# Six blocks of nodes move from dense aggregation to gathered tails in the first of three graph aggregations

## What was changed

In the first aggregation the number of dense blocks goes from 50 to 44 and that of tails from 48 to 54. Tails are no longer laid out one to a step with a pause: 11 of the 43 steps that take tails take two, both from the sparse end, the other 32 take one. The helper work for each finished tile (take, settle, finish, the small products) gets a third place in such steps. In the second aggregation 20 blocks instead of 14 are built late, in six bunches of four visits a step, and their stores and first uses are placed by the step in which the last visit falls. A third buffer for u is added. The number of products of the second and third aggregations does not change. The diff, cut to its core:

```diff
--- before.py
+++ after.py
@@ -32,10 +32,10 @@
 EPS = 1e-5
 SLOPE = 0.01
 BANK = 512
-STEPS = (50, 64, 64)
+STEPS = (44, 64, 64)
 GROUPS = STEPS[0]
 HEAD = GROUPS * P
-TAIL_EDGE = 283264
+TAIL_EDGE = 265472
 RING = (5, 3, 4)
 ONES = (5, 3, 3)
 HOTS = 3
...
@@ -53,14 +53,13 @@
 BUILD_BANKS = (0, 1, 5)
 LATE_BANKS = (4, 5)
 LATE_FROM = 4
-LATE_SPOTS = (10, 34, 58, 82)
+LATE_SPOTS = (6, 22, 38, 54, 70, 84)
 LATE_TURN = 94
 LATE_RUN = 16
 LATE_RUNS = P // LATE_RUN
 LATE_BUFS = 2
 FIRST_DUE = 150
 EMPTY = 9
-PAUSE = 25
 LATE = 2
 
 ALU = mybir.AluOpType
...
@@ -202,7 +201,12 @@
     gathered_to, so_far, tail_order, sub_order = [], [0] * max(RING), [], []
     for nth in range(3):
         firsts = list(range(STEPS[nth] - GROUPS, tails))
-        tail_order.append(firsts if nth else [i for pair in zip(firsts[tails // 2 - 1::-1], firsts[tails // 2:]) for i in pair])
+        if nth == 0:
+            twos = tails - (GROUPS - 1)
+            two_at = [1 + int((k + 0.3) * (GROUPS - 1) / twos) for k in range(twos)]
+            ones, pairs = iter(range(tails - 2 * twos)[::-1]), iter(range(tails - 2 * twos, tails))
+            tails_first = [[]] + [[next(pairs), next(pairs)] if s in two_at else [next(ones)] for s in range(1, GROUPS)]
+        tail_order.append(firsts if nth else [i for here in tails_first for i in here])
         sub_order.append([u for i in tail_order[nth] for u in subs_of[i]])
         for m, u in enumerate(sub_order[nth], subs_before[nth]):
             so_far[m % RING[nth]] += subs[u][2]
...
@@ -218,33 +221,39 @@
         v = w - starts_at[GROUPS]
         return LATE_FROM + v // per_step, LATE_SPOTS[v % per_step // LATE_AT_ONCE]
 
-    late_from = LATE_FROM + steps_each + 2
-    built_in = [{}, dict(zip(range(late_from, late_from + steps_each * (STEPS[1] - GROUPS), steps_each), range(GROUPS, STEPS[1]))), {}]
-    assert max(built_in[1]) < STEPS[1] - 1
     run_of = [(unit_nodes[q][0] - HEAD) // LATE_RUN for q in range(len(units))]
     last_of_run = [max(q for q in range(len(units)) if run_of[q] == n) for n in range((STEPS[1] - GROUPS) * LATE_RUNS)]
     late_stores = len(last_of_run)
+    store_at = [s + (e > tiles // 2) for s, e in [spot_of(visits_to[q] - 1) for q in last_of_run]]
+    built_in = [{}, {store_at[(b + 1) * LATE_RUNS - 1] + 2: GROUPS + b for b in range(STEPS[1] - GROUPS)}, {}]
+    assert len(built_in[1]) == STEPS[1] - GROUPS and max(built_in[1]) < STEPS[1] - 1
 
     def stored_runs(b, n):
 
         return 16 * (GROUPS // 2 + (n + LATE_BUFS - 1 - b) // LATE_BUFS)
 
-    due_at, tail_at, dense_at, order, rank_at, places = [], [], [], [], [], []
+    due_at, tail_at, dense_at, order, rank_at, places, places_to = [], [], [], [], [], [], []
     for nth in range(3):
         steps = STEPS[nth]
         before_sub = [sum(n * max(1.0, 18 / tail_visits[i]) for i, _, n in subs[first_sub[nth]:u]) for u in range(n_subs)]
         due_at.append([int(FIRST_DUE + (steps * tiles - 8 - FIRST_DUE) * before_sub[u] / before_sub[-1]) for u in range(n_subs)])
-        ends_at = {due_at[nth][subs_of[i][-1]] // tiles if nth else e + 1 + (e >= PAUSE - 1): i for e, i in enumerate(tail_order[nth])}
-        assert len(ends_at) == tails_of[nth] and min(ends_at) >= (2 if nth else 1) and max(ends_at) < steps
-        tail_at.append([ends_at.get(s) for s in range(steps)])
+        if nth == 0:
+            tail_at.append(tails_first)
+        else:
+            ends_at = {due_at[nth][subs_of[i][-1]] // tiles: i for e, i in enumerate(tail_order[nth])}
+            assert len(ends_at) == tails_of[nth] and min(ends_at) >= 2 and max(ends_at) < steps
+            tail_at.append([[ends_at[s]] if s in ends_at else [] for s in range(steps)])
         if nth == 0:
             dense_at.append(list(range(steps)))
         else:
             kept = iter(dense_at[-1][:-3:-1] + dense_at[-1][:-2])
             dense_at.append([built_in[nth][s] if s in built_in[nth] else next(kept) for s in range(steps)])
-        places.append(2 * steps + EMPTY)
-        pairs = [(dense_at[nth][s], None if tail_at[nth][s] is None else GROUPS + tail_at[nth][s]) for s in range(steps)]
-        tile_at = [t for pair in pairs for t in (pair if nth else pair[::-1])]
+        tails_here = [[GROUPS + i for i in here] or [None] for here in tail_at[nth]]
+        here_of = [[d] + a if nth else a + [d] for d, a in zip(dense_at[nth], tails_here)]
+        places_to.append([int(a) for a in np.cumsum([len(here) for here in here_of])])
+        places.append(places_to[nth][-1] + EMPTY)
+        assert len(here_of[-1]) == len(here_of[-2]) == 2
+        tile_at = [t for here in here_of for t in here]
         tile_at[-2:-2] = [None] * EMPTY
         order.append([t for t in tile_at if t is not None])
         rank_at.append([None if t is None else order[nth].index(t) for t in tile_at])
...
@@ -573,7 +581,11 @@
 
         def ticks_of(nth, s):
 
-            return range(2 * s, 2 * s + 2 if s < STEPS[nth] - 1 else places[nth])
+            first = places_to[nth][s - 2] + 2 if s >= 2 else 2 * s
+            return range(first, (places_to[nth][s - 1] if s else 0) + 2 if s < STEPS[nth] - 1 else places[nth])
+
+        last_first = ticks_of(0, GROUPS - 1)[0]
+        assert [j for s in range(GROUPS) for j in ticks_of(0, s)] == list(range(places[0]))
 
         def unit_bank(q):
 
...
@@ -614,26 +626,33 @@
         take_before, settle_before, finish_before = {}, {}, {}
         for g in range(1, GROUPS):
             s = g - 1
-            due = [] if tail_at[0][s] is None else subs_of[tail_at[0][s]]
-            for e, n in enumerate(due):
-                w = starts_at[g] + 1 + 2 * e if e < 2 else in_slot(g, 0.44 + 0.36 * (e - 2) / max(1, len(due) - 3))
+            due = [(k, n) for k, i in enumerate(tail_at[0][s]) for n in subs_of[i]]
+            n_first = len([n for k, n in due if k == 0])
+            for e, (k, n) in enumerate(due):
+                if e < 2:
+                    w = starts_at[g] + 1 + 2 * e
+                elif len(tail_at[0][s]) == 1:
+                    w = in_slot(g, 0.44 + 0.36 * (e - 2) / max(1, len(due) - 3))
+                else:
+                    w = in_slot(g, 0.18 + 0.14 * (e - 2) / max(1, n_first - 3) if k == 0 else 0.5 + 0.3 * (e - n_first) / (len(due) - n_first - 1))
                 sub_after.setdefault(w, []).append(n)
                 ready_before.setdefault(hot_at(max(starts_at[1], w - 20)), []).append(n)
                 gather_at.setdefault(max(starts_at[1], w - 40), []).append(n)
-            for e in range(2):
-                take_before.setdefault(during(starts_at[g] + 1 if e else in_slot(s, 0.85)), []).append(2 * s + e)
-                settle_before.setdefault(during(in_slot(g, 0.66 if e else 0.22)), []).append(2 * s + e)
-                finish_before.setdefault(during(in_slot(g, 0.78 if e else 0.4)), []).append(2 * s + e)
-        last_due = subs_of[tail_at[0][-1]]
-        take_before.setdefault(during(in_slot(GROUPS - 1, 0.85)), []).append(2 * GROUPS - 2)
+            js = ticks_of(0, s)
+            for e, j in enumerate(js):
+                take_before.setdefault(during(starts_at[g] + 1 if j == js[-1] else in_slot(s, 0.85 if j == js[-2] else 0.38)), []).append(j)
+                settle_before.setdefault(during(in_slot(g, ((0.22, 0.66) if len(js) == 2 else (0.16, 0.48, 0.76))[e])), []).append(j)
+                finish_before.setdefault(during(in_slot(g, ((0.4, 0.78) if len(js) == 2 else (0.28, 0.56, 0.84))[e])), []).append(j)
+        last_due = subs_of[tail_at[0][-1][0]]
+        take_before.setdefault(during(in_slot(GROUPS - 1, 0.85)), []).append(last_first)
         hots_before_batch = [next(i for i in range(len(hots)) if hots[i][0] == k) for k in range(n_batches)]
         key_before = {hots_before_batch[k] + min(5, sum(f[0] == k for f in hots) - 1): k + 1 for k in range(1, batches_to[0] - 1)}
         key_before[HOTS] = 1
         visit_at = [(q, b * batches[k][1] * tiles, j, batches[k][2][i + b]) for q, (k, i, m) in enumerate(units) for b in range(m) for j in range(batches[k][2][i + b])]
         hot_of = [(i, e) for i, (_, m, _, _, n) in enumerate([(f[0], f[2], 0, 0, f[4]) for f in hots]) for e in range(m * n)]
         CAST, TURN_DST, GET_DST, TURN_SRC, GET_SRC = 100, 180, 230, 260, 310
-        turned = (10, 10, deepest_tail - 20)
-        assert GET_SRC < visits_in[0] - 20 and tails * 10 <= BANK and 0 < turned[2] <= 10
+        turned = (BANK // tails, BANK // tails, deepest_tail - 2 * (BANK // tails))
+        assert GET_SRC < visits_in[0] - 20 and 0 < turned[2] <= BANK // tails
         room_steps = sum(1 + sum(vs[i] != vs[i - 1] for i in range(1, len(vs))) for vs in [b[2] for b in batches] + [tail_visits])
         chunk_rank = [[max(order[nth].index(t) for t in range(c * HALF, (c + 1) * HALF)) for c in range(halves)] for nth in range(2)]
         chunk_order = [sorted(range(halves), key=lambda c: chunk_rank[nth][c]) for nth in range(2)]
...
@@ -1199,8 +1219,8 @@
```

(85 more changed lines are left out.)

## The program it belongs to

```python
h = jnp.maximum(_layernorm(x), 0.0)
# layer 0: norm = deg_inv[src] * deg_inv[dst], both factors by degree of destination
m = norm[:, None] * (h[dst] + h[dst] * h[src] @ W1_w.T + W1_b)
out = segment_sum(m, dst, n)
x = x + jnp.where(out >= 0, out, 0.01 * out)
h = jnp.maximum(_layernorm(x), 0.0)
# layer 1, twice: mean over the incoming edges
def sage(h, Ws, Wn, b):
    agg = segment_sum(h[src], dst, n)
    return h @ Ws.T + (agg / jnp.maximum(deg, 1.0)[:, None]) @ Wn.T + b
x = x + sage(jnp.maximum(sage(h, Ws0, Wn0, b0), 0.0), Ws1, Wn1, b1)
```

## The kernel as it stood

| what | value |
|---|---|
| time, median of 3 (lowest to highest) | 3608.7 us (3603.91 to 3609.13) |
| the profiled execution's own time, and its span | 3606.61 us, 3604.9 us |
| busy share of the span: PE, PEld, DVE, ACT, POOL | 91%, 78%, 77%, 61%, 71% |
| 1450 to 1650 us, first aggregation: dense products (98 a step) | 691, so 28.4 us a step |
| 1450 to 1650 us, busy: PE, DVE, ACT, POOL | 191.10, 163.78, 127.59, 153.67 us |
| 2000 to 2300 us (second aggregation), busy: PE, DVE, ACT, POOL | 298.63, 230.03, 232.16, 217.37 us |
| 2700 to 3100 us, busy: PE, DVE, ACT, POOL | 388.86, 275.56, 224.04, 275.55 us |
| granted clock of TensorE, 1450 to 1650 and 2000 to 2300 us | 0.98 and 1.00 |

### Its profile

The page is one execution under the profiler, slowest core; times in us unless marked ns, Lnnn a source line. Parts: engine busy times, 40 slices in busy tenths (PEclk is TensorE's granted clock), DMA queues, the critical chain, the costliest instruction groups (busy, mean ns, idle before and its releaser), DMA issues.

```text
span 3604.9 us, 74727 instructions
## 1 busy us (share of the span) xinstructions
PE 3272.4 (91%) x26412; PEld 2795.3 (78%) x26412; DVE 2774.2 (77%) x7631; ACT 2200.2 (61%) x4235; POOL 2547.9 (71%) x2533
## 2 busy tenths in 40 slices
PE   0058899999999999999899999999998999999998
PEld 0045566666666666666699999999998999999998
DVE  6779898988888888878477777777775777777776
ACT  1423466666666666666477777777775555555554
POOL 7616877777767777777377777766774777777775
PEclk9978999999999999999999999999999999999999
DMA  7362355555555555555877777777779777777775
GB/s 202 85 154 83 113 149 153 155 159 157 160 159 159 157 163 168 161 158 158 281 242 250 257 254 246 245 246 245 250 250 302 253 253 249 250 255 252 247 250 183
DMA packets 521514, 731.27 MB, mean 203 GB/s; under 512 B 68718, under 2 KB 459603, under 8 KB 520635
## 3 DMA queue, kind: packets, MB, share of 16 engines
q1 hardware_dynamic: 347010, 406.66, 34.6%
q0 software_dynamic: 116048, 284.86, 27.4%
q10 hardware_dynamic: 58080, 34.88, 3.3%
HBM read 552.54 MB, written 174.54 MB: 202 GB/s over the span
## 4 chain that ended last, share of the span: by engine, by line
PE 63%; POOL 18%; DVE 8%; issue 7%; DMA 3%; ACT 1%; ACTq 0%; DVEq 0%; POOLq 0%; SPq 0%
PE ps L1736 45%; POOL ring_r L1501 11%; PE ps L1700 8%; PE ps L1641 6%; POOL arena L1501 4%; POOL arena L1476 3%; DVE arena L2026 3%; DVE arena L2031 3%; PE ps L1676 2%; DMA ring_r<-parts,arena 2%; PE ps L1654 1%; PE ps L1666 1%; DMA arena<-parts,arena 0%; DVE arena L2103 0%; DMA table<-arena 0%
## 5 line engine op out<-in xcount | busy, mean ns | idle before, releaser
L1501 POOL DMA_INDIRECT ring_r<-parts,arena x1322 | 1307.0, 989 | 545.5 <-issue 375.9
L1736 PE MATMUL ps<-Xr,cast_r 128*128 128x256 f32 (+1 forms) x12544 | 1646.7, 286 | 13.5 <-DMA Xr<-parts 12.2
L1736 PEld LDWEIGHTS ps<-Xr,cast_r 128*128 128x128 f32 x12544 | 1551.5, 190 | 22.9 <-issue 11.7
L1284 ACT ACTIVATE arena<-ps 128x392 fp8e3<-128x392 f32 x2048 | 989.2, 497 | 606.4 <-PE ps L1700 592.4
L1400 ACT ACTIVATE cast_r<-arena 128x896 fp32r<-128x896 fp8e3 x1024 | 958.2, 951 | 593.9 <-PE ps L1736 585.4
L1501 POOL DMA_INDIRECT arena<-parts,arena x984 | 1063.5, 1081 | 319.8 <-issue 295.1
L1736 PE MATMUL ps<-arena 128*128 128x388 bf16 x4900 | 1123.1, 329 | 32.0 <-DVEq L2106 31.2
L1700 PE MATMUL ps<-arena 128*128 128x196 bf16 (+1 forms) x5550 | 1032.2, 239 | 34.5 <-DVE arena L2031 25.2
L2026 DVE TENSOR_TENSOR arena<-arena 128x384 bf16<-128x384 bf16 (+4 forms) x1618 | 564.5, 381 | 143.3 <-PE ps L1700 137.8
L1700 PEld LDWEIGHTS ps<-arena 128*128 128x128 bf16 x5550 | 498.1, 100 | 224.3 <-DVE arena L2031 42.4
L2031 DVE TENSOR_TENSOR arena<-arena 128x588 bf16<-128x588 bf16 (+4 forms) x1618 | 659.8, 440 | 0.0
(11 more groups left out here) (191 smaller groups left out, 1730.4 us busy)
## 6 DMA issues: line engine op xcount, KB each, us to landing
arena<-counts SPq DMA_DIRECT2D x97, 1568.0 KB
counts<-arena SPq DMA_DIRECT2D x50, 1568.0 KB, 6.5
arena<-counts_late SPq DMA_DIRECT2D x27, 1568.0 KB
Xr<-parts SPq DMA_DIRECT2D x28, 896.0 KB, 12.3
counts_late<-arena SPq DMA_DIRECT2D x112, 196.0 KB, 2.8
ring_r<-parts,arena POOLq DMA_INDIRECT x1322
arena<-table SPq DMA_DIRECT2D x294, 64.0 KB
arena<-parts,arena POOLq DMA_INDIRECT x984
```

Source lines behind the costliest of these rows:

```text
L1284: act.activation(to, ps[:, unit_bank(q), 0:(b - a) * tiles].rearrange("p (n a) -> p a n", n=b - a), ACT.Copy, saturate=False).then_inc(s_e ...
L1501: pool.indirect_dma_start(to, None, parts_of[nth], bass.IndirectOffsetOnAxis(ap=tail_idx[:, i, first + c:first + c + 1], axis=0)).then_inc ...
L1736: m = pe.matmul(bank(b, 0, w), counts_of, rows_of, start=e == 0, stop=e == tiles - 1, skip_group_check=True)
```

## A guess before measuring

The prediction took GpSimd's gather issue to bound the first aggregation and TensorE the second: 3609 + 202 (gathers) - 22 (waiting) - 25 (faster gathers) + 35 (visits) = 3799 us, forecast as 3800 us, range 3740 to 3850.

## Measured

Slower: a run takes 10.9% more time than it did.

The changed kernel takes 4000.28 us (median of 8, 3992.01 to 4011.64) against 3606.7 us for the kernel before on the same chip (3600.45 to 3609.13): ratio 1.1093, 95% interval 1.1077 to 1.1109. It is slower, as forecast, but by 394 us and not by 191, and it lies outside the range.

The account below looks back on a forecast made before the run.

Parts of the forecast that it names:

- GpSimd sets the pace of the first aggregation, at about 1.3 us a gather: First aggregation: GpSimd and TensorE both full; each gather costs GpSimd 1.33 us, and 21 gathers fill a step's 28.4 us.
- 152 more gathers at 1.33 us, 22 us of waiting gone, 25 us for faster gathers, 155 us in all: First aggregation, GpSimd's path: six new tails add 202 us; less waiting gives back 22 us, gathers at 1.30 us about 25.
- 384 more visits cost 35 us in the second aggregation: Second aggregation: 384 more visits at no more than 0.13 us each, +49 us at most, taken as +35 us.
- The working gave 49 us: Second aggregation: upper figure for 384 more visits at no more than 0.13 us each, before +35 us was taken.
- The second aggregation stays bound by TensorE: Second aggregation: TensorE remains the limit, so the added visits are priced by its time, taken as +35 us.
- The sum: Whole kernel: 3609 + 202 - 22 - 25 + 35 = 3799 us, with the third aggregation untouched.
- Steps with two tails cannot make up their time in the others: First aggregation: two-tail steps, some 37 gathers or 49 us, cannot be evened out, since the ring holds five subgroups.
- The way to the other side, gathers that run faster so that TensorE's smaller work decides: First aggregation rival: faster gathers let TensorE's work decide, some 75 us less, 3535 us; called unlikely, chance of faster 0.07.

## Afterwards

### Why the prediction was right about the direction and wrong about the size

The kernel became 394 us slower (3606.7 to 4000.3 us). The main cause is in two parts: GpSimd, already full, got 152 more gathers to issue (+155 us in the first aggregation), and the denser packing of the late builds in the second aggregation, six bunches of visits a step and not four, made TensorE wait for ScalarE's evictions, and ScalarE for stores, some 205 us. The direction was forecast for the first of these reasons; the second, larger part was not foreseen.

- **GpSimd sets the pace of the first aggregation, at about 1.3 us a gather: right.** The page of the kernel before shows GpSimd at 71% of the span, but its gaps called issue are part of the price: between 700 and 1700 us it waited for TensorE 21.8 us before and 1.2 us after. With 148 gathers left out of the changed kernel and nothing else, the last gather of the first aggregation started 190 us earlier, 1.29 us for each (1.18 to 1.29 us, by which execution of this first aggregation one compares with). With 344 of the dense products left out instead, the time did not fall (4005 against 4000 us), and TensorE waited longer for rows to land. So in a first aggregation paced by GpSimd, taking 588 dense products away from TensorE brought nothing. By the Trainium skill, "Perfetto Trace Analysis", DMA Instruction — SWDGE (GPSIMD), the end that the profiler gives for such an instruction is that of generating descriptors, not of moving data. By that, the 1.0 us of a gather's record leaves out the moving of its rows. The trace agrees: the records of the changed kernel stay at 1.0 us in the mean while TensorE waits up to 6.8 us for rows to land.
- **152 more gathers at 1.33 us, 22 us of waiting gone, 25 us for faster gathers, 155 us in all: right in sum.** The last gather starts 154.7 us later; in the four profiled executions with this first aggregation the shift is 139 to 155 us, so the match to the microsecond is luck. The wait fell from 21.8 to 1.2 us in 1000. The gather went from 1.33 to 1.31 us, not quite to the 1.30 assumed (984 gathers x 0.03 us are 30 us and not 25); that VectorE pressing less made it faster was not tested.
- **384 more visits cost 35 us in the second aggregation: the size came out, in part by luck.** The working gave 49 us, and nothing in it led from there to 35. With both delays below removed the second aggregation was 35.3 us longer than before, 0.09 us a visit; what is left of waits (8.6 us in 800 ahead of the visits) is in it.
- **The second aggregation stays bound by TensorE: wrong, and this is the step that failed.** It was busy for 797.8 us of 800 before and for 669.6 after. The sum priced the added visits by TensorE's time and did not ask whether ScalarE and the stores could keep up with six bunches a step. With the bunches of the kernel before packed six to a step and no visit more, that kernel became slower by 162 us. Two things did it:
  - *Stores.* The counts are stored in runs of 16 nodes, and three runs a step are finished into two buffers. The second run was stored only at the start of the next step, right behind a 1568 KB load, and landed 7.3 to 9.4 us later in 32 stores of the chain that ended last, while its buffer was wanted at once. No run tells whether the load ahead of it or the traffic of other queues made it so late. Storing it in its own step took 78 us out of the second aggregation (4000 to 3900 us in all), and ScalarE's waits for stores, 91.6 us in 800, vanished.
  - *Evictions.* Every bunch of four visits fills both banks (of PSUM, where TensorE leaves its results) that these visits use, and ScalarE evicts it after a cast that itself waits for TensorE. The bunches of the change leave 8 to 16 products, 1.0 to 1.9 us, for cast and eviction that take 1.8 us; the kernel before left 20 to 25. With the evictions one cast sooner as well, another 126 us went (3900 to 3784 us in all), and the wait for evictions fell to 0.8 us in 800.
  - The two are not independent: evictions one cast sooner, with the stores left late, took 4036 us, more than the change itself. ScalarE's waits for stores rose to 231 us in 800. TensorE was busy as long as in the changed kernel, but its waits for evictions were fewer and longer (41 of up to 5.8 us, not 99 of up to 3.1), and its products slower, 304 ns and not 290, at a granted clock of 0.91 and not 0.99. So 78 and 126 us are the parts in the order in which they were removed, not two fixed prices.
- **Steps with two tails cannot make up their time in the others: no loss of its own shows.** GpSimd waited for TensorE 1.2 us in 1000, so uneven steps cost it nothing; TensorE bore them, with 129.9 us of waiting for rows in the same 1000.
- **The way to the other side, gathers that run faster so that TensorE's smaller work decides: did not happen.** The gathers took 1.31 us where they took 1.33.

What adds up in the profiled executions: 155 (gathers) + 78 (stores) + 126 (evictions) + 35 (what is left, visits) = 394 us, with the third aggregation 1 us shorter. The last three are differences between the same stretch of successive kernels, so they add up by construction. With both delays removed the kernel still takes 3784 us, 5.2% more than before: its first aggregation is 142 us longer than before, its second 35 us longer and its third 3 us shorter, so the dense products that were taken away brought no stretch a gain to speak of.

### What to carry to other kernels

Before work is moved from one full engine to another, count what the other spends for each item with its issuing gaps: a GpSimd that was busy for 757 of 1000 us by its records was full at 1.3 us a gather. Work that is packed denser in time is priced by more than its busy time: for each buffer and bank it goes through, compare the new distance between two uses with the time that eviction, store and landing take (here 1.0 to 1.9 us against 1.8, and a buffer wanted at once against a landing after 7.9), and look at where the release stands in the program order of the engine that does it. When one of two such delays is removed alone, expect a part of the gain, or a loss.

### What the runs showed of the hardware

- A store of 196 KB issued about 1.5 us after a 1568 KB load by the same engine landed 7.9 us later, and 32 stores at this place of a step of the changed kernel took 7.3 to 9.4 us; those of the kernel before whose landing the trace gives took 2.8 us in the median and 4.4 us at most.
- A gather of 128 rows costs GpSimd about 0.95 us and 0.30 us of issuing gap at the least, and 1.30 to 1.33 us in the mean, whether TensorE is full or waits for it.
- The clock granted to TensorE lay lower where it waited more and for longer at a time. In the first aggregation (1200 to 1650 us) it was 0.99 before, 0.93 in the changed kernel, which waits for gathered rows 44 times between 700 and 1700 us, 129.9 us in all and up to 6.8 us, and 0.91 with 344 products fewer (50 times, 165.6 us, up to 7.6 us). In the second aggregation (2050 to 2850 us), with TensorE idle for 130 and 128 us of 800, it was 0.99 in the changed kernel, where 99 waits for evictions took up to 3.1 us, and 0.91 with the evictions sooner and the stores late, where 41 took up to 5.8 us.
